# Grouped attention turned by a diagonal of 1/z in place of the identity

### Which function is being tuned?

```python
k_full = jnp.concatenate([k_ctx, k], axis=1)          # 1500 + 56 keys, 4 groups
v_full = jnp.concatenate([v_ctx, v], axis=1)
...
scores = jnp.einsum('blhd,bmhd->bhlm', q, k_full) * scale + mask
probs = jax.nn.softmax(scores, axis=-1)
out = jnp.einsum('bhlm,bmhd->blhd', probs, v_full)
out = out.reshape(B, L, NUM_HEADS * HEAD_DIM)
return out @ wo
```

### What was edited?

The exponentials stay as they are. VectorE makes a 112x112 block `over`, the identity with its rows multiplied by 1/z, and the instruction that turns a chunk is a matmul with `over` in place of a transpose with the identity. `over` and `own_e` have four buffers; `own_probs` is gone; the wait for the own blocks' turn moves from VectorE to ScalarE.

```diff
--- before.py
+++ after.py
@@ -1966,8 +1966,8 @@
         qb = sb("qb", [128, 2, HG, S], F32R)
         probs = sb("probs", [PAIR, 2, NB, BANK], F32)
         later_f = probs[0:S, 0, 0, 0:S + PAIR]
-        own_e = sb("own_e", [PAIR, 2, S], F32)
-        own_probs = sb("own_probs", [PAIR, 4, S], F32)
+        own_e = sb("own_e", [PAIR, 4, S], F32)
+        over = sb("over", [PAIR, 4, PAIR], F32)
         probsT = sb("probsT", [CH, 2, NCH + 1, 2 * PAIR], F32)
         bmax = sb("bmax", [PAIR, UNITS, NB + 1], F32)
         rmax = sb("rmax", [PAIR, 2], F32)
@@ -2032,15 +2032,15 @@
                 wait(pe, "ga_scaled", u + 1)
                 for n in range(NB):
                     for j in range(4):
-                        last = pe.transpose(ps[0:CH, u % 2, n, j * PAIR:(j + 1) * PAIR],
-                                            probs[:, u % 2, n, j * CH:(j + 1) * CH], core.ident[0:PAIR, 0:PAIR])
+                        last = pe.matmul(ps[0:CH, u % 2, n, j * PAIR:(j + 1) * PAIR],
+                                         probs[:, u % 2, n, j * CH:(j + 1) * CH], over[:, u % 4, :], start=True, stop=True)
                     last.then_inc(sem["ga_turned"], 1)
                     if k >= 0 and n == 0:
                         turn_own(k)
 
             def turn_own(k):
                 for i in range(2):
-                    last = pe.transpose(own_t(i, 1), own_probs[:, (2 * k + i) % 4, :], core.ident[0:PAIR, 0:PAIR])
+                    last = pe.matmul(own_t(i, 1), own_e[:, (2 * k + i) % 4, :], over[:, (2 * k + i) % 4, :], start=True, stop=True)
                 last.then_inc(sem["ga_own_turned"], 1)
 
             def products(k, chunks):
@@ -2117,9 +2117,8 @@
                 dve.reciprocal(rz[:, u % 2:u % 2 + 1], zs[:, u % 2:u % 2 + 1]).then_inc(sem["ga_rz"], 1)
                 wait(dve, "ga_rz", 2 * m + 2)
                 wait(dve, "ga_own_turned", u // 2 - 1)
-                dve.tensor_scalar(own_probs[:, u % 4, :], own_e[:, u % 2, :], rz[:, u % 2:u % 2 + 1], None, ALU.mult)
-                dve.tensor_scalar(probs[:, u % 2, :, :], probs[:, u % 2, :, :],
-                                  rz[:, u % 2:u % 2 + 1], None, ALU.mult).then_inc(sem["ga_scaled"], 1)
+                dve.tensor_scalar(over[:, u % 4, :], core.ident[0:PAIR, 0:PAIR], rz[:, u % 2:u % 2 + 1], None, ALU.mult)\
+                   .then_inc(sem["ga_scaled"], 1)
 
             top_of_banks(0)
             own_top(0, 2)
@@ -2151,7 +2150,8 @@
                 bias = nmax[:, u % 2:u % 2 + 1]
                 act.activation(probs[:, u % 2, :, :], ps[0:PAIR, u % 2, 0:NB, 0:BANK], ACT.Exp, bias=bias, scale=scale,
                                accum_out=z[:, u % 2, 0:1]).then_inc(sem["ga_exped"], 1)
-                act.activation(own_e[:, u % 2, :], own_s(u, 1), ACT.Exp, bias=bias, scale=scale,
+                wait(act, "ga_own_turned", u // 2 - 1)
+                act.activation(own_e[:, u % 4, :], own_s(u, 1), ACT.Exp, bias=bias, scale=scale,
                                accum_out=z[:, u % 2, 1:2]).then_inc(sem["ga_exped"], 1)
 
             def own_out(k):
```

### Where does the old version spend its time?

The page is one execution under the profiler, slowest core; times in us unless marked ns, Lnnn a source line. Parts: engine busy times, 40 slices in busy tenths (PEclk is TensorE's granted clock), DMA queues, the critical chain, the costliest instruction groups (busy, mean ns, idle before and its releaser), DMA issues. The chain is left out here.

```text
span 572.2 us, 9626 instructions; the slowest of 8 cores (555.2 to 572.2 us)
## 1 busy us (share of the span) xinstructions
PE 473.9 (83%) x3446; PEld 339.6 (59%) x3467; DVE 417.1 (73%) x839; ACT 270.2 (47%) x440; POOL 189.1 (33%) x110
## 2 busy tenths in 40 slices
PE   2996899879989997656992879888899984999777
PEld 1664567546656675512771557667777643788644
DVE  4687988855789999677993669897458575887143
ACT  2225353333434453305995558989336453435112
POOL 0434543222445556249940008005032232000000
PEclk9998999989999999765997799998879996899969
DMA  8996657999547899659599953300360202960000
GB/s 212 246 316 190 166 155 172 308 286 261 146 114 197 223 269 258 172 158 241 138 214 199 236 125 103 120 1 3 111 241 1 74 2 72 314 261 1 1 1 5
DMA packets 69294, 90.31 MB, mean 158 GB/s; under 512 B 8017, under 2 KB 56703, under 8 KB 68991
## 3 DMA queue, kind: packets, MB, share of 16 engines
q1 hardware_dynamic: 69033, 89.57, 56.6%
q10 hardware_dynamic: 214, 0.12, 0.1%
HBM read 72.73 MB, written 16.96 MB: 157 GB/s over the span
## 5 line engine op out<-in xcount | busy, mean ns | idle before, releaser
L1125 PE MATMUL kv_ps<-kv_wp,kv_cp 128*125 128x512 f32 x576 | 152.7, 413 | 11.6 <-DVE kv_cp L963 10.8
L1125 PEld LDWEIGHTS kv_ps<-kv_wp,kv_cp 128*125 128x125 f32 x576 | 105.7, 192 | 39.6 <-issue 15.6
L1463 DVE CUSTOM_DVE_ANT_0 qa_t<-qa_ps,key_scale 128x1024 f32<-128x1024 f32 x84 | 98.3, 1192 | 21.8 <-issue 19.0
L1554 ACT ACTIVATE qa_r<-qa_t,qa_bias,q_scale 128x2048 f16<-128x2048 f32 (+1 forms) x42 | 86.0, 2047 | 0.2
L1024 POOL TENSOR_TENSOR kv_cp<-kv_ct,kv_cp 128x1000 fp32r<-128x1000 f32 x23 | 53.9, 2342 | 92.2 <-ACT kv_cp L1053 92.2
L981 DVE TENSOR_TENSOR kv_kv<-kv_ps,kv_bias 125x512 f32<-125x512 f32 x96 | 64.6, 678 | 21.6 <-PE kv_ps L1125 16.1
L1359 PE MATMUL qa_ps<-keys_place,q_block 128*128 128x512 bf16 (+3 forms) x171 | 51.2, 425 | 21.7 <-DMA keys_place<-key_int_dram 15.9
L1371 PEld LDWEIGHTS qa_pt<-qa_ident_h,qa_r 128*128 128x128 f16 (+1 forms) x658 | 44.2, 103 | 33.1 <-ACT qa_r L1554 15.7
L1371 PE MATMUL qa_pt<-qa_ident_h,qa_r 128*128 128x128 f16 (+1 forms) x658 | 53.9, 229 | 9.6 <-ACT qa_r L1554 8.3
L1319 POOL TENSOR_TENSOR qa_vh<-place,wp 128x1024 f16<-128x1024 f32 (+1 forms) x18 | 40.3, 2274 | 58.7 <-PE qa_pv_ps L1388 49.3
L1032 POOL TENSOR_TENSOR kv_k<-kv_kv,kv_rs 125x1024 f16<-125x1024 f32 x24 | 47.6, 1984 | 32.6 <-DVE kv_rs L1004 32.6
(11 more groups left out here) (350 smaller groups left out, 774.7 us busy)
## 6 DMA issues: line engine op xcount, KB each, us to landing
kv_ct<-in_ctxT SPq DMA_DIRECT2D x24, 500.0 KB, 7.7
place<-v_dram SPq DMA_DIRECT2D x22, 512.0 KB, 6.8
v_dram<-kv_kv SPq DMA_DIRECT2D x24, 448.0 KB
key_scale<-in_L1w SPq DMA_DIRECT2D x4, 1536.0 KB, 14.0
key_scale<-scales_dram SPq DMA_DIRECT2D x24, 250.0 KB, 5.1
key_scale<-scales_dram SPq DMA_DIRECT2D x22, 256.0 KB, 7.4
place<-in_L1w SPq DMA_DIRECT2D x2, 1536.0 KB, 17.7
place<-in_L3w SPq DMA_DIRECT2D x2, 1536.0 KB, 16.3
```

Source lines behind the costliest of these rows:

```text
L1125: last = pe.matmul(self.ps[0:CH, m % KV_BANKS, :], self.cp[:, q % 2, x, k, c * CH:(c + 1) * CH], self.wp[:, y, k, :], start=((k, x, y) == ...
L1463: dve.tensor_tensor_reduce(out=t[:, piece % TSLOTS, at:at + m], in0=ps[:, n % 2, 0:m], in1=core.key_scale[0:TR, u * UNIT:u * UNIT + m], sc ...
L1554: act.activation(r[:, piece % RSLOTS, 0:m], t[:, piece % TSLOTS, 0:m], ACT.Exp, bias=bias[:, i % 2:i % 2 + 1], scale=core.q_scale[:, i:i + ...
```

### What were the times without the change?

| | before |
|---|---|
| median of 2 runs | 570.6 us (568.71 to 572.49) |
| the profiled execution, its time / span of its slowest core | 574.07 us / 572.2 us |
| TensorE busy | 473.9 us (83%) |
| VectorE busy | 417.1 us (73%) |
| ScalarE busy | 270.2 us (47%) |

### What happened to the run time?

Run time went up by 1.5%.

The kernel is slower by 1.5%: the ratio of its times to those before is 1.0149, with a 95% interval of [1.0097, 1.0201] (medians 579.95 us of 11 runs and 572.13 us of 10; the ratio leaves disturbed runs out, the medians don't). On 572 us that is +8.5 us. The profiled execution took 580.21 us.

A forecast was written before the change was run, and what follows sets the result against it. The prediction took TensorE to set the pace where the change acts. Later turns +10.5 us, first turn +2.3 and own blocks +0.9 make +13.7, less 2 returned, about +11.5: 582 us, range 576 to 587.

The forecast's parts named there:

- TensorE sets the pace, so VectorE's relief is off the path: Grouped attention, 515 to 520 us: TensorE busy all 5.00 us, VectorE 4.05; about 1 us less VectorE per unit saves nearly nothing.
- A turn as a product takes two records, read from the products with V: Turns of chunks: as fp32 products they go from 96 to 192 records, since 48 products with V show 96.
- A second record costs what the first does, 125 ns: Turns on TensorE: each added record takes 125 ns at full clock, with 204 ns as upper bound.
- Seven later turns: Turns after the first: seven at 1.5 us more each, 10.5 us added on TensorE.
- The own blocks: Turns of the own blocks: eight more records of 0.11 us each, 0.9 us added on TensorE.
- The first turn costs 2.3 us more: First turn of the stage: it took 2.27 us before, and doubled records add 2.3 us.
- About 2 us come back from the shorter chain of VectorE: First units: about 1 us back at the first turn's 0.39 us wait, perhaps another 1 from small TensorE gaps.
- The forecast of the sum: +11.5 us (its terms give 11.7): Whole kernel: +13.7 us added less 2 us returned, about +11.5 us, so 582 us, 2.0% slower.
- The rival: Turns: second record reuses the loaded block or one record suffices; up to 0.5 us gained per unit, 567 us; no separate chance.

### Why was the prediction right, and where its terms were off?

The prediction was 582 us, 576 to 587, slightly slower; 1.0149 times the 570.6 us it started from is 579.1, inside the range. That it came out under 2% slower was nearly a toss-up in the prediction (0.50, against 0.48 for more).

The main cause of the outcome: an fp32 product is two records on TensorE where an fp32 transpose is one, and TensorE has next to no slack in this stage. The turns went from 96 to 192 records, the own blocks from 8 to 16, and the time from group to group, at full clock, from 12.21 to 15.32 us. With the products put in alone, on the identity and with VectorE still dividing, the period was 15.31 us and the kernel 1.87% slower [1.0093, 1.0281]; with the diagonal kept, but it and all that is turned rounded to fp32r, one record for each turn, it was 12.11 us and the ratio 0.9981 [0.9941, 1.0022].

- *TensorE sets the pace, so VectorE's relief is off the path.* Right for the later groups. With VectorE relieved and transposes kept (the division left out), the period stayed 12.21 us; after the change VectorE's waits for TensorE are 21.7 us instead of 4.6.
- *A turn as a product takes two records, read from the products with V.* Right: 48 such products showed 96 records before, and the turns now do the same. The Trainium skill's page "Perfetto Trace Analysis", section Transposes, advises a transpose over a standard matmul for a logical transpose, since transposes skip the arithmetic. By that rule the change had to cost TensorE time, and the trace agrees for fp32: 15.31 us a group with products on the identity, 12.21 with transposes. For fp32r the measured period of the product, 12.11 us, was no worse than the transposes' 12.21, so there the measurement decides otherwise.
- *A second record costs what the first does, 125 ns.* Nearly right. The measured one is 3.11/26 = 120 ns, and a turn of a unit takes 2.81 us of weight loads in place of 1.50, 1.3 more. Seven later turns, forecast at +1.5 us each (10.5 us), cost 9.1 us, 1.4 us too much. The own blocks, 0.9 us in the sum, take what is left of the 3.11 us of a group after two turns, 0.5 us: 0.15 for their own weight loads, 0.15 for the gap behind them, the rest where they cut a turn in two. In four groups that is 2.0 us, 1.1 us too little.
- *The first turn costs 2.3 us more.* Too large. It took 2.27 us in the trace before because the clock fell to 0.50 within it (0.70 from 492 to 493 us, 0.50 after); on a core that had 1.00 there it took 1.56 us. In the changed kernel it took 2.85 us at 1.00, so +1.3. A duration read at a low clock was taken as a property of the turn. With this the added work is 9.1 + 1.3 + 2.0 = 12.4 us at full clock, where the prediction had 13.7.
- *About 2 us come back from the shorter chain of VectorE.* Near in size, half wrong in its reason. At full clock the stage grew by 9.7 us, so 2.7 of the 12.4 came back, in the first units. With products on the identity alone, VectorE still dividing, the stage took 0.9 us more than with the whole change, both at full clock (10.86 us against 10.34 from the first turn to the first turn of own blocks, and a wait of 0.39 us ahead of it that the change removes). So the shorter chain gives 0.9 us. The other 1.8 us the longer turns fill by themselves; most of it is the gap of 1.06 us in which TensorE waited for VectorE's copies of turned blocks, gone with either kind of product. The prediction also read only one wait for the division; a second, of 0.21 us, stands before the third turn, and the group's row has 0.6 us for both.
- *The forecast of the sum: +11.5 us (its terms give 11.7).* The size failed in part: 9.7 us at full clock, 8.5 by the ratio. Of the 3.2 us between the terms and the ratio, 1.3 is added work taken too large and 0.7 return taken too small. The last 1.2 is within the interval of the ratio, 3 us to either side, and within what the low clock moves: seven of eight cores ran the output projection behind the stage, the same code in both kernels, at a median of 505 to 526 ns a record before, none after, and the time behind the stage went from 30.65 to 28.55 us. In a second pair of traces it was 30.3 and 29.5. The prediction looked only at the stage. That the change causes this isn't shown.
- *The rival, a second record that costs nearly nothing and a gain from the shorter chain, 567 us.* It didn't happen in fp32; in fp32r it did for the cost, but its gain didn't show: 570.7 us, against 571.4 before.

### What carries over to other kernels?

Before folding a scale into the operand that turns a block, count TensorE's records: in the trace an fp32 transpose is one and an fp32 product two, so the fold moves work to TensorE, and what it takes from VectorE came back here only where TensorE waited, in the first units. With the operands rounded to fp32r the product was one record and cost nothing. Price such a change by the period between two equal marks at a clock of 1.00: it was the same to 0.05 us in both traces of each kernel, where the stage's length moved by 2 us. Price the first units apart, on a core whose clock is 1.00 there. Relief of an engine that isn't full showed up here mostly as its waiting (21.7 us for TensorE instead of 4.6) and hardly as time (0.9 us).

### What was not expected of the hardware?

The fp32r product with the diagonal was as quick as the transpose: 1.50 us of weight loads for twelve in both, 12.11 against 12.21 us a group; the own blocks' two loads took 0.18 us against 0.22.

A stretch of low granted clock (0.50 to 0.76) moved among the start of the stage, the projection after it and the experts. The output projection was slow on 7 and 7 of 8 cores in two traces of the kernel before, on 0 and 0 in two of the changed one, on 5 with products on the identity, on 4 with transposes and no division, on 1 with fp32r. Between the two kernels it moved the time behind the stage by 2.1 us in one pair of traces and 0.8 in the other, against the 8.5 us that the change costs. What places it wasn't tried and stays open.
